# Two more half products of the scan handed from VectorE to GpSimd, in the first and the last direction

## The diff under test

`SHARED_PAIRS` lists the odd pairs whose second tile GpSimd multiplies. It held pairs 11, 19 and 27; now it holds 3, 11, 19, 27 and 29. So in each of the two layers VectorE leaves out two products, GpSimd does them between the two drives of pair j + 3, and two more rows of C are loaded for it. The flags count the longer list.

```diff
-SHARED_PAIRS = tuple(j + 1 for j in TURNED if j >= MS and j % MS == 2)
+SHARED_PAIRS = tuple(j + 1 for j in TURNED if j % MS == 2) + (PAIRS - MS // 2 + 1,)
```

## The program it belongs to

```
def step(h, inp):
    ut, dt, bt, ct = inp
    dA = jnp.exp(dt[..., None] * A)
    h = dA * h + dt[..., None] * bt[:, :, None, :] * ut[..., None]
    y = jnp.sum(h * ct[:, :, None, :], axis=-1)
    return (h, y)
```

## The kernel as it stood

| | before |
|---|---|
| time, median of 3 | 682.14 us |
| the profiled execution's own time | 681.08 us |
| its span on the slowest core | 679.3 us |
| TensorE busy | 551.0 us (81%) |
| VectorE busy | 530.5 us (78%) |
| ScalarE busy | 510.2 us (75%) |
| GpSimd busy | 390.4 us (57%) |
| chain that ended last | TensorE 27%, ScalarE 24%, VectorE 7%, GpSimd 1% of the span |

### Its profile

One profiled execution on the slowest core, in us unless ns is written; L12 is line 12 of the kernel. 1 busy time (PEld: TensorE's weight loads), 2 busy tenths in 40 slices (PEclk: granted clock), 3 DMA queues, 4 the chain that ended last, 5 costly groups with the idle time before them and its releaser, 6 DMA issues.

```text
span 679.3 us, 7659 instructions; the slowest of 8 cores (675.7 to 679.3 us)
## 1 busy us (share of the span) xinstructions
PE 551.0 (81%) x2645; PEld 289.8 (43%) x2645; DVE 530.5 (78%) x545; ACT 510.2 (75%) x904; POOL 390.4 (57%) x192
## 2 busy tenths in 40 slices
PE   8968686859779797768785976988799798888986
PEld 3533443424333244343443532344497533433464
DVE  2879899998999477999899999934643545789655
ACT  5699898897993589989889799332374644899962
POOL 2499989989887058999998999642430100000000
PEclk9998787798899998989787889998799899999999
DMA  8654844746532005484573663100000000000000
GB/s 258 235 129 122 194 102 118 177 109 163 134 77 62 0 10 130 112 198 108 133 177 86 170 138 87 47 1 0 1 1 0 1 0 1 0 1 1 1 1 9
DMA packets 15927, 55.99 MB, mean 82 GB/s; under 512 B 3056, under 2 KB 3568, under 8 KB 15632
## 3 DMA queue, kind: packets, MB, share of 16 engines
q1 hardware_dynamic: 15888, 55.50, 32.4%
HBM read 44.87 MB, written 1.18 MB: 68 GB/s over the span
## 4 chain that ended last, share of the span: by engine, by line
PE 27%; ACT 24%; DVE 7%; issue 2%; POOL 1%; DMA 1%; SPq 0%; DVEq 0%; ACTq 0%; POOLq 0%
ACT fourth L782 8%; PE P_y L1404 4%; PE P_m L1519 2%; PE P_b L1519 2%; PE P_y L1767 2%; ACT P_b L805 2%; ACT delta L994 2%; ACT soft L994 2%; ACT P_m L805 2%; ACT spare L994 2%; ACT fourth L994 1%; PE P_m L1758 1%; PE P_b L1794 1%; PE P_c L1794 1%; PE P_m L1404 1%
## 5 line engine op out<-in xcount | busy, mean ns | idle before, releaser
L782 ACT ACTIVATE fourth<-padded,b_turned 128x128 f32<-128x128 f32 x480 | 147.6, 388 | 13.8 <-PE P_b L1519 13.6
L581 POOL TENSOR_TENSOR prod<-prod,spare 128x1024 f32<-128x1024 f32 x42 | 98.4, 2363 | 8.1 <-DVE prod L1113 7.9
L1519 PE MATMUL P_m<-shared_weights,fourth 128*128 128x128 f32 x256 | 46.5, 340 | 63.0 <-ACT fourth L782 62.9
L1404 PE MATMUL P_y<-state,shared_weights 128*64 128x512 f32 x288 | 78.3, 664 | 12.1 <-DVE state L1122 6.2
L1113 DVE TENSOR_TENSOR_SCAN prod<-spare,P_m 128x1024 f32<-128x1024 f32 x32 | 73.0, 2281 | 13.8 <-ACT spare L805 11.9
L1113 DVE TENSOR_TENSOR_SCAN state<-P_m,fourth 128x1024 f32<-128x1024 f32 x32 | 72.8, 2275 | 8.8 <-issue 3.2
L1519 PEld LDWEIGHTS P_m<-shared_weights,fourth 128*128 128x128 f32 x256 | 36.7, 173 | 89.0 <-ACT fourth L782 83.7
L1113 DVE TENSOR_TENSOR_SCAN prod<-spare,P_b 128x1024 f32<-128x1024 f32 x32 | 72.3, 2259 | 0.0
L1404 PE MATMUL P_y<-prod,shared_weights 128*64 128x512 f32 x288 | 71.1, 609 | 0.0
L1113 DVE TENSOR_TENSOR_SCAN state<-P_b,nrm 128x1024 f32<-128x1024 f32 x30 | 68.1, 2270 | 0.0
L1122 DVE TENSOR_TENSOR state<-state,P_c 128x1024 f32<-128x1024 f32 (+1 forms) x60 | 67.7, 1167 | 0.0
(11 more groups left out here) (343 smaller groups left out, 1149.6 us busy)
## 6 DMA issues: line engine op xcount, KB each, us to landing
spare<-bc_store SPq DMA_DIRECT2D x94, 256.0 KB, 4.5
fourth<-bc_store SPq DMA_DIRECT2D x46, 256.0 KB, 4.4
soft<-soft SPq DMA_DIRECT2D x18, 256.0 KB, 5.2
shared_weights<-in_shared_w SPq DMA_DIRECT2D x1, 3892.0 KB, 24.0
lqhk<-delta SPq DMA_DIRECT2D x12, 256.0 KB, 6.1
delta<-delta SPq DMA_DIRECT2D x6, 256.0 KB, 5.8
delta<-in_pick_w SPq DMA_DIRECT2D x1, 1024.0 KB, 10.3
bc_store<-bc_rows SPq DMA_DIRECT2D x4, 256.0 KB, 3.0
```

The lines of the kernel that those rows point to most:

```text
L581: last = nc.gpsimd.tensor_tensor(place(pair, dh), place(pair, dh), slots[load % 3], ALU.mult)
L782: last = nc.scalar.activation(to, du, ACT.Identity, scale=b_turned[:, kk // 2, n:n + 1])
L1404: return nc.tensor.matmul(out[:, part], lhsT, rhs[:, part], start=start, stop=stop)
L1519: last = nc.tensor.transpose((P_m, P_b)[dh][:, b * 128:b * 128 + 128], turned_drive[:, dh, b * 128:b * 128 + 128], sw("ident"))
```

## A guess before measuring

No one engine sets the pace; whichever hands over last closes each period. Twice 2.8 us, plus about 1, less something for ScalarE's slack, gave about 5 us of loss: 687.2 us, range 682.3 to 690.5.

## Measured

The kernel now needs 2.6% more time.

With the change the kernel takes 698.68 us, the median of 5 runs (697.42 to 700.71), against 682.14 us for the kernel before beside it. The ratio is 1.0257 with a 95% interval of 1.0237 to 1.0277: slower by 16.5 us, where 5 us were forecast, and outside the range.

What follows compares the result with a forecast made beforehand.

Steps and rivals of the forecast that it cites:

- That it would be slower, and where: Direction 4's third period and direction 1's second: TensorE waits for the shared product; about 5 us slower, chance 0.72 of over 0.3%.
- the late start of the last direction's sums: Direction 4, third period: TensorE's sums, begun at 209.38, start 3.7 us later, the shared product ending near 213.1.
- That TensorE's work only moves: Direction 4, third period: TensorE starts 3.7 us later, less 0.85 us idle, losing about 2.8 us per layer.
- That the second period's delay is hidden: Direction 1, second period: odd scan 2.1 us late, nearly all hidden by turning drives in layer 1; 1 us left in layer 2.
- The slack in ScalarE's chain: Whole sum: an unspecified something taken off twice 2.8 plus about 1 us, leaving about 5 us.
- the row of the last drive: Direction 4, third period: it lands late, so the last pair's first drive ends at 210.7, the shared product near 213.1.
- The way to the other side: Last drive's row lands earlier or sums have slack; all four products shorten the path: 678 us; faster by over 0.3%, chance 0.12.

## Looking back

### Why the prediction was right in its direction and wrong in its size

**The main cause.** GpSimd delivers the half product of pairs 3 and 29 (their second tile times C) about 4 us later than VectorE did, because it comes to it only behind the products of the even pair and a drive. TensorE, which adds the odd pair first, begins those sums 15.2 to 15.6 us after the period's first scan instead of 11.1 to 11.7. Behind the idle time, about 5 us on the slowest core, its clock is halved, so eight matmuls take 3.68 us instead of 1.94, and VectorE's next odd scan waits over 5 us for them. Four such places, two per layer, cost 2.6, 3.1, 4.5 and 6.2 us, 16.4 us together where the kernel lost 16.5; the four VectorE products saved were worth 1.16 us each and went into the waits. With each place alone the loss was 0.73% (direction 1) and 2.0% (direction 4).

**That it would be slower, and where: right.** The prediction named both places, and TensorE's sums waiting for a product that stands behind a drive. It put the late start of the last direction's sums at 3.7 us; 3.9 to 4.1 were measured. In direction 1 it put the half product 13.4 us after a scan of VectorE on the core it read (52.5 to 65.9 us, from the second scan of pair 2); on the slowest core after, 13.3 were measured (54.6 to 67.9).

**That TensorE's work only moves: the step that failed first.** The prediction carried durations over: sums of 1.9 us, and a chain to the end of the layer that starts 3.7 us later and ends 2.8 us later, 5.6 us for both layers. These two places cost 10.7 us. Behind a wait of 5.71 us the first sums ran 3.68 us and the next pair's 3.12 instead of 1.9, at a granted clock of 0.50 and 0.62, which adds 1.7 and 1.2 us on a chain without a gap. Of the clock's two levels, 1.2 and 2.4 GHz, 0.50 is the lower. The Trainium skill, "TensorE: Matmul & The Clock Gate", section "What's actually happening", describes a gate that passes half of the pulses when the array has been idle; the trace agrees, with 1.00 before the wait, 0.50 behind it, and 1.00 at the layer's end. The trace of the kernel before held the warning: behind an idle time of 3.89 us, at a clock of 0.50, eight matmuls that turn a drive took 1.97 us, and 1.09 in the next period, at 1.00.

```profile
71.24 1.97 PE L1519 MATMUL P_m<-shared_weights,fourth 128*128 128x128 f32 x8 [3.89 <-ACT fourth L782]
...
84.44 1.09 PE L1519 MATMUL P_m<-shared_weights,fourth 128*128 128x128 f32 x8 [2.62 <-ACT fourth L782]
```

With four matmuls of zero weights issued into each wait the sums took 1.94 us again in most cases, and the kernel 695.5 us: about 5.4 us of the loss was the clock, and some 12 us remained with the sums hardly any earlier. The two layer ends then cost 6.3 us, near the 5.6 forecast: at full clock this term was about right.

**That the second period's delay is hidden: the other step that failed.** The prediction let TensorE's turning of the next drives hide nearly all of a delay of 2.1 us in layer 1, with 1 us left in layer 2. The odd scan came 4.0 us later, and 2.6 and 3.1 us of it stayed. The clock is only part of this too: with the zero matmuls the odd scan came 2.3 us later, about as forecast, and 2.0 and 1.8 us still stayed. The margin was read from TensorE, but behind the late scan VectorE set the pace: in the changed kernel it worked on without idle time. The idle time that it could give up in the two periods behind this scan was 1.86 us on the core that the prediction read, and 0.5 us on the median core.

**The slack in ScalarE's chain** was taken off the sum without a row: 5.6 and 1 make 6.6, and the forecast was 5. Beyond the idle time just named no run shows such a gain. The places alone cost 10.0 us even with the zero matmuls.

**Why the product is late: half of it seen.** The prediction named the row of the last drive. It does come late (1.33 us of waiting, then 0.65 for the new row), and the product's end came out nearly as forecast (15.0 and 15.2 us after the scan of pair 28 in the median core, against 14.8). But the rows that it was read from already held another part: pair 27, in the period before, is shared too, and its half product keeps GpSimd busy for 2.36 us. With pair 29 shared in place of pair 27 GpSimd waits for VectorE, no row is late, the sums start 11.9 us after the scan, the end of the layer takes 25.1 and 26.7 us instead of 30.9, and the kernel 687.3 us. In the layer with 26.7 us all eight cores took 3.4 to 3.7 us for the sums, behind waits of 1.9 us and less; where they took 1.94 the end of the layer took 25.1 us, as before the change. How much of this is the lag and how much the rows was not separated. With pair 29 added and its product moved ahead of the drives the kernel took 691.5 us: the row was then 2.72 us late, and the last products ran slower. The rows alone, without the products, cost 4 us (686.0), of which the end of the layers explains 1.7. In direction 1 GpSimd has no gap for the whole start of the layer; that the lag is the cause there too is read from the trace and was not tried.

**The way to the other side**, in the prediction, was that all four products shorten the path, 678 us. No run came near it: at these places VectorE's next odd scan waits for the sums of the tile that it handed over, and the 1.16 us saved go into that wait.

### What to carry to other kernels

Before work goes to an engine with a low busy share, read at the very place whether that engine waits there for anyone: GpSimd was 57% busy over the span, but had no idle time at the first place, and at the other only waits for its rows. Two handovers in neighbouring periods are not two independent ones: pair 29 was much cheaper without pair 27 before it. Read the slack that is to hide a delay on the engine that closes the period, and on more than one core. And when a change makes TensorE wait, cost the matmuls behind the wait at both levels of the clock: here 30 of the 32 sums behind the new waits ran slow, and with pair 29 in place of pair 27 still 11 of 16, though those waits were 1.9 us and less.

### What the runs showed that was not expected

GpSimd's last two products take 4.7 us together in all sixteen cases (eight cores, two layers) of the kernel before, and 6.6 us in all sixteen where the half product of pair 29 was moved ahead of the drives; in the kernel with the zero matmuls, in thirteen. In these kernels VectorE's last scan, the only one whose two inputs both lie in SBUF, runs beside them. In the profiled core of the kernel with the moved product that scan took 3.16 us beside products of 6.65; in the kernel before it was the scan that stretched, to 4.05 us on the slowest core, beside 4.68:

```profile
215.80 4.05 DVE L1113 TENSOR_TENSOR_SCAN state<-spare,nrm 128x1024 f32<-128x1024 f32 x1
213.03 4.68 POOL L581 TENSOR_TENSOR prod<-prod,spare 128x1024 f32<-128x1024 f32 x2
```

The Trainium skill, "SBUF — State Buffer", section "Who interferes with whom", says that a VectorE instruction with two SBUF inputs contends with a GpSimd instruction that reads SBUF, and that the order of issue decides who waits; these numbers agree: in the kernel before the scan began with GpSimd's second product under way, and it was the scan that grew; in the kernel with the moved product it began during the first, and the second product took 4.3 us instead of 2.4. Making one of the two earlier moved the cost to the other, and in that kernel TensorE waited 1.6 us per layer for the last product in the median core.
